# Three sums over experts unrolled, with weights read in place and a new order of units

## The edit

`expert_sum` no longer uses the engines' loop: each engine's work on all experts is written out. The copies to `w_s` and the biases' copies on GpSimd are gone, and TensorE and ScalarE read the weights and biases of each expert where the DMA put them. The one DMA of all weights becomes one DMA per expert, counted in lots with a semaphore each. TensorE issues the outputs of a half two units after the half's last unit, so units of the next expert stand between an expert's last unit and its last outputs. In `l0f` the shared expert (weight 1.0) comes first, and the first 8 units with the outputs that fall due among them stand on TensorE between the router's two rounds of transposes, while VectorE does its part of 7 units after every second round of the router.

```diff
--- before.py
+++ after.py
@@ -2409,8 +2409,7 @@
         token_attention(env, "l2a", d ** -0.5, tok, t["l2a_wo4"], causal=False)
-def expert_sum(env, tag, E, F, glu, router, weights, biases=None, route_n=0):
+def expert_sum(env, tag, E, F, glu, router, weights, biases=None, first=0, early=0):
@@ -2418,109 +2417,145 @@
     nc = env.nc
     FC = F // P
     cols = (2 if glu else 1) * F + FC * D
-    uses = 2 * FC
+    uses, LAG = 2 * FC, 2
+    order = [(first + i) % E for i in range(E)]
+    n_units = E * uses
+    lots = [(0, 1)] + [(a, min(a + 4, E)) for a in range(1, E, 4)]
+    lot_of = lambda e: next(i for i, (a, b) in enumerate(lots) if a <= e < b)
+    def outputs_due(v):
+        for e in range(E):
+            for hf in range(2):
+                at = e * uses + (hf + 1) * FC - 1 + LAG
+                if at == v or (v == n_units - 1 and at > v):
+                    yield e, hf
     with Phase(env, tag) as ph:
         w_all = ph.sb("w_all", [P, E, cols])
-        w_s = ph.sb("w_s", [P, cols])
         hid = ph.sb("hid", [P, 2, FC, BANK])
         act = ph.sb("act", [P, 2, BANK])
         gu = ph.ps("gu", [P, 2, 2, BANK])
         yo = ph.ps("yo", [P, 2, BANK])
         misc = ph.ps("misc", [P, 2, BANK])
         n = norm_buffers(ph, misc)
-        loaded, staged, used = ph.sem("loaded"), ph.sem("staged"), ph.sem("used")
+        loaded, b_loaded = [ph.sem(f"loaded{i}") for i in range(len(lots))], ph.sem("b_loaded")
         gu_full, act_ready, hid_ready = ph.sem("gu_full"), ph.sem("act_ready"), ph.sem("hid_ready")
         y_full, y_done = ph.sem("y_full"), ph.sem("y_done")
         w_ready, vec = ph.sem("w_ready"), ph.sem("vec")
         if biases is not None:
             b1_all = ph.sb("b1_all", [P, E])
-            b1_s = ph.sb("b1_s", [P, 1])
-        r = router(ph, misc, w_ready, loaded)
-        n_load = 1 + (biases is not None)
+        r = router(ph, misc, w_ready, b_loaded)
         with nc.Block() as block:
             @block.sync
             def _(eng):
                 r["sync"](eng)
                 if biases is not None:
-                    eng.dma_start(b1_all[:, :], biases).then_inc(loaded, 16)
-                eng.dma_start(w_all[:, :, :], weights).then_inc(loaded, 16)
+                    eng.dma_start(b1_all[:, :], biases).then_inc(b_loaded, 16)
+                for i, (a, b) in enumerate(lots):
+                    for e in sorted(order[a:b]):
+                        eng.dma_start(w_all[:, e, :], weights[:, e, :]).then_inc(loaded[i], 16)
             @block.gpsimd
             def _(eng):
-                eng.sem_inc(used, 1)
                 r["gpsimd"](eng)
-                eng.wait_ge(loaded, 16 * n_load)
-                with eng.Fori(0, E) as e:
-                    eng.wait_ge(used, e + 1)
-                    eng.tensor_copy(w_s[:, :], w_all[:, e, :]).then_inc(staged, 1)
-                    if biases is not None:
-                        eng.tensor_copy(b1_s[:, :], b1_all[:, bass.ds(e, 1)]).then_inc(staged, 1)
             @block.tensor
             def _(eng):
-                r["tensor"](eng)
-                with eng.Fori(0, E) as e:
-                    eng.wait_ge(staged, n_load * e + n_load)
-                    u = 0
-                    for hf in range(2):
+                def unit(v):
+                    e, u = divmod(v, uses)
+                    hf, c = divmod(u, FC)
+                    a, b = lots[lot_of(e)]
+                    if u == 0:
+                        eng.wait_ge(loaded[lot_of(e)], 16 * (b - a))
+                    if v >= 2:
+                        eng.wait_ge(hid_ready, v - 1)
+                    for k in range(2 if glu else 1):
+                        o = k * F + c * P
+                        mm = eng.matmul(gu[:, v % 2, k, :], w_all[:, order[e], o:o + P],
+                                        env.XT[:, hf * BANK:(hf + 1) * BANK], start=True, stop=True)
+                    mm.then_inc(gu_full, 1)
+                def output(e, hf):
+                    eng.wait_ge(hid_ready, e * uses + (hf + 1) * FC)
+                    if e > 0:
+                        eng.wait_ge(y_done, 8 * (e - 1) + 4 * hf + 4)
+                    for q in range(4):
                         for c in range(FC):
-                            if u >= 2:
-                                eng.wait_ge(hid_ready, e * uses + u - 1)
-                            for k in range(2 if glu else 1):
-                                mm = eng.matmul(gu[:, u % 2, k, :], w_s[:, k * F + c * P:k * F + (c + 1) * P],
-                                                env.XT[:, hf * BANK:(hf + 1) * BANK], start=True, stop=True)
-                            mm.then_inc(gu_full, 1)
-                            u += 1
-                    for hf in range(2):
-                        eng.wait_ge(hid_ready, e * uses + (hf + 1) * FC)
-                        for q in range(4):
-                            for c in range(FC):
-                                mm = eng.matmul(yo[:, hf, q * P:(q + 1) * P], hid[:, hf, c, q * P:(q + 1) * P],
-                                                w_s[:, cols - FC * D + c * D:cols - FC * D + (c + 1) * D],
-                                                start=(c == 0), stop=(c == FC - 1))
-                        mm.then_inc(y_full, 1)
-                    eng.wait_ge(y_done, 8 * e + 8)
-                    eng.sem_inc(used, 1)
+                            o = cols - FC * D + c * D
+                            mm = eng.matmul(yo[:, hf, q * P:(q + 1) * P], hid[:, hf, c, q * P:(q + 1) * P],
+                                            w_all[:, order[e], o:o + D], start=(c == 0), stop=(c == FC - 1))
+                    mm.then_inc(y_full, 1)
+                def steps():
+                    for v in range(n_units):
+                        unit(v)
+                        for e, hf in outputs_due(v):
+                            output(e, hf)
+                        yield
+                aside = steps()
+                r["tensor"](eng, aside, early + 1)
+                for _ in aside:
+                    pass
                 norm_tensor(ph, eng, n)
             @block.scalar
             def _(eng):
                 r["scalar"](eng)
-                with eng.Fori(0, E) as e:
-                    if biases is not None:
-                        eng.wait_ge(staged, 2 * e + 2)
-                    for u in range(uses):
-                        eng.wait_ge(gu_full, e * uses + u + 1)
+                if biases is not None:
+                    eng.wait_ge(b_loaded, 16)
+                for v in range(n_units):
+                    e, u = divmod(v, uses)
+                    hf, c = divmod(u, FC)
+                    eng.wait_ge(gu_full, v + 1)
+                    if glu:
+                        if v >= 2:
+                            eng.wait_ge(hid_ready, v - 1)
+                        eng.activation(act[:, v % 2, :], gu[:, v % 2, 0, :], ACT.Gelu).then_inc(act_ready, 1)
+                    else:
+                        if e > 0:
+                            eng.wait_ge(y_full, 2 * (e - 1) + hf + 1)
+                        eng.activation(hid[:, hf, c, :], gu[:, v % 2, 0, :], ACT.Relu,
+                                       bias=b1_all[:, order[e]:order[e] + 1]).then_inc(hid_ready, 1)
+                norm_scalar(ph, eng, n)
+            @block.vector
+            def _(eng):
+                chain = Chain(eng, vec)
+                def add(e, hf):
+                    eng.wait_ge(y_full, 2 * e + hf + 1)
+                    if e > 0:
+                        eng.wait_ge(y_done, 8 * (e - 1) + 4 * hf + 4)
+                    for q in range(4):
+                        tt = hf * 4 + q
+                        x = env.X[:, tt, :]
+                        eng.scalar_tensor_tensor(x, yo[:, hf, q * P:(q + 1) * P], r["w"][:, tt, order[e]:order[e] + 1],
+                                                 x, ALU.mult, ALU.add).then_inc(y_done, 1)
+                def steps():
+                    for v in range(n_units):
+                        e, u = divmod(v, uses)
+                        hf, c = divmod(u, FC)
                         if glu:
-                            if u >= 2:
-                                eng.wait_ge(hid_ready, e * uses + u - 1)
-                            eng.activation(act[:, u % 2, :], gu[:, u % 2, 0, :], ACT.Gelu).then_inc(act_ready, 1)
-                        else:
-                            eng.activation(hid[:, u // FC, u % FC, :], gu[:, u % 2, 0, :], ACT.Relu,
-                                           bias=b1_s[:, 0:1]).then_inc(hid_ready, 1)
-                norm_scalar(ph, eng, n)
-            @block.vector
-            def _(eng):
-                chain = Chain(eng, vec)
-                r["vector"](eng, chain)
+                            eng.wait_ge(act_ready, v + 1)
+                            if e > 0:
+                                eng.wait_ge(y_full, 2 * (e - 1) + hf + 1)
```

(38 more changed lines are left out.)

## What the kernel has to compute

```python
def _L0_ffn_ref(hidden_states, gate_w, Wg, Wu, Wd, Ws_g, Ws_u, Ws_d):     # e = 16, s = 1024
    cap = int(s * F_C / e)                                                # 128 tokens per expert
    scores = jax.nn.softmax(logits, axis=-1).transpose(0, 2, 1)
    topk_w, topk_idx = jax.lax.top_k(scores, cap)
    ...
    h = jax.nn.gelu(g, approximate=False) * u                             # 256 hidden
    eo = jnp.einsum('becf,edf->becd', h, Wd) * topk_w[..., None]
    ...
    shared = jnp.einsum('bsf,df->bsd', jax.nn.gelu(gs, approximate=False) * us, Ws_d)
    return out + shared

def _L1_ffn_ref(hidden_states, Wg, W1, W2):                               # 8 experts, 2 per token, gelu * gate, 256 hidden
    ...
def _L3_ffn_ref(x, W1, b1, W2, b2, Wg, bg):
    gate = jax.nn.softmax(jnp.einsum('bsd,de->bse', x, Wg) + bg, axis=-1)
    h = jax.nn.relu(jnp.einsum('bsd,edh->bseh', x, W1) + b1)              # 8 experts, 128 hidden
    y = jnp.einsum('bseh,eho->bseo', h, W2) + b2
    return jnp.einsum('bse,bseo->bso', gate, y)
```

## Where the time went without the edit

| what | value |
|---|---|
| time, median of 3 runs | 8261.68 us (8258.61 to 8270.13) |
| profiled execution: its own time | 8258.71 us |
| profiled execution: span of the trace | 8256.9 us |
| TensorE busy over the span | 7085.1 us (86%) |
| VectorE busy over the span | 5368.8 us (65%) |
| ScalarE busy over the span | 3438.1 us (42%) |
| GpSimd busy over the span | 3058.7 us (37%) |
| TensorE busy, 2180 to 2224 us (router of `l0f`) | 1.29 of 44 us, granted clock 0.50 |
| TensorE busy, 2224 to 2458 us (experts of `l0f`) | 194.21 of 234 us, granted clock 0.94 |
| TensorE busy, 3966 to 4076 us (experts of `l1f`) | 91.26 of 110 us, granted clock 0.95 |
| TensorE busy, 8192 to 8246 us (experts of `l3f`) | 37.07 of 54 us, granted clock 0.90 |

### Profiler output for the unedited kernel

How to read it: one execution, slowest core, us unless ns; L and a number is a source line. 1 busy time by engine, 2 the same in 40 slices (tenths; PEclk the granted TensorE clock), 3 DMA queues, 4 the chain that set the end, 5 groups by cost and what they waited for, 6 DMA issues and landing times. The chain is left out here.

```text
span 8256.9 us, 110776 instructions
## 1 busy us (share of the span) xinstructions
PE 7085.1 (86%) x38895; PEld 3121.9 (38%) x38895; DVE 5368.8 (65%) x8319; ACT 3438.1 (42%) x5970; POOL 3058.7 (37%) x2426
## 2 busy tenths in 40 slices
PE   7998899999678799999697999999999956676855
PEld 6786222222243343443322434443344321222344
DVE  4554888888434466666474666666666667888744
ACT  2332577777322244444253444444444421222421
POOL 1110000000000188888102888888888932000000
PEclk9998899999797899999898999999999977788956
DMA  1000000000000111010001110111011000000000
GB/s 34 2 2 9 10 9 8 7 9 4 33 1 10 28 30 43 14 42 1 20 7 28 30 43 17 41 30 43 27 30 38 5 11 3 1 0 0 0 4 12
DMA packets 64501, 141.19 MB, mean 17 GB/s; under 512 B 18265, under 2 KB 33057, under 8 KB 59394
## 3 DMA queue, kind: packets, MB, share of 16 engines
q1 hardware_dynamic: 63586, 134.00, 6.3%
q10 hardware_dynamic: 384, 0.39, 0.0%
HBM read 77.88 MB, written 33.95 MB: 14 GB/s over the span
## 5 line engine op out<-in xcount | busy, mean ns | idle before, releaser
L1043 POOL TENSOR_TENSOR l2x_acc<-l2x_acc,l2x_PR 128x512 f32<-128x512 f32 (+1 forms) x1430 | 1840.1, 1320 | 248.5 <-ACT l2x_PR L1282 243.7
L1282 ACT ACTIVATE l2x_PR<-l2x_ring_b 128x512 f32<-128x512 f32 x1632 | 910.6, 598 | 1040.9 <-PE l2x_ring_b L1155 1032.8
L1369 DVE TENSOR_REDUCE l2x_mx<-l2x_ring_a 128x1 f32<-128x1024 f32 x768 | 907.1, 1219 | 352.6 <-PE l2x_ring_a L1112 337.4
L1747 ACT ACTIVATE l0xs_PR<-l0xs_ring_b 128x512 f32<-128x512 f32 x1632 | 886.2, 596 | 436.5 <-PE l0xs_ring_b L1656 430.9
L1779 DVE TENSOR_REDUCE l0xs_mx<-l0xs_ring_a 128x1 f32<-128x1024 f32 x768 | 906.3, 1220 | 237.1 <-PE l0xs_ring_a L1627 231.2
L1043 POOL TENSOR_TENSOR l1x_acc<-l1x_acc,l1x_PR 128x512 f32<-128x512 f32 x710 | 914.4, 1322 | 120.6 <-ACT l1x_PR L1282 118.4
L1166 PE MATMUL l2x_oacc<-l2x_PR,l2x_V 128*64 128x512 f32 x3264 | 780.8, 603 | 0.0
L1282 ACT ACTIVATE l1x_PR<-l1x_ring_b 128x512 f32<-128x512 f32 x816 | 453.6, 598 | 542.8 <-PE l1x_ring_b L1155 538.8
L1155 PE MATMUL l2x_ring_b<-l2x_qb,l2x_kb_ones 66*128 66x512 f16 x1632 | 622.0, 381 | 0.0
L1154 PE MATMUL l2x_ring_b<-l2x_qa,l2x_ka 128*128 128x512 f16 x1632 | 621.0, 381 | 0.4 <-ACT l2x_PR L1282 0.4
L2456 POOL COPY l0f_w_s<-l0f_w_all 128x768 f32 x17 | 14.0, 822 | 1634.3 <-DMA l0f_w_all<-in_l0f_w 1391.9
(11 more groups left out here) (809 smaller groups left out, 11686.8 us busy)
## 6 DMA issues: line engine op xcount, KB each, us to landing
l2x_ka<-l2x_k_parts SPq DMA_DIRECT2D x28, 816.0 KB
l2x_k_parts<-l2x_stage SPq DMA_DIRECT2D x84, 256.0 KB
l2x_kb_ones<-l2x_k_parts SPq DMA_DIRECT2D x14, 816.0 KB
l1x_ka<-l1x_k_parts SPq DMA_DIRECT2D x12, 816.0 KB
l1x_k_parts<-l1x_stage SPq DMA_DIRECT2D x36, 256.0 KB
l0f_w_all<-in_l0f_w SPq DMA_DIRECT2D x1, 6528.0 KB, 18.3
l1x_kb_ones<-l1x_k_parts SPq DMA_DIRECT2D x6, 816.0 KB
l1x_ka<-l1x_stage SPq DMA_DIRECT2D x24, 128.0 KB
```

The source lines that it names most:

```text
L1043: eng.tensor_tensor(to, to, pr, ALU.add).then_inc(summed, 1)
L1282: eng.activation(PR[:, k % NP_, :], ring_b[:, k % RB, :], ACT.Exp, scale=scale).then_inc(e_ready, 1)
L1369: eng.tensor_reduce(m[:, tt, c:c + 1], slot[:, :], AX.X, ALU.max).then_inc(a_free, 1)
L1747: eng.activation(PR[:, k % NP_, :], ring_b[:, k % RB, :], ACT.Exp, scale=scale).then_inc(e_ready, 1)
```

## On the chip

The edit cost 33.7% of the run time.

The changed kernel takes 11063.69 us (median of 4 runs, 11039.89 to 11080.14), against 8265.9 us for the kernel before in the same runs: a ratio of 1.3374, 95% interval 1.3333 to 1.3415. The forecast was 8174 us.

A forecast was written before the change was run, and what follows sets the result against it. TensorE was taken to bound the sums over experts, standing idle between experts. Gaps of 38.6, 16.9 and 15.8 us plus 12.0 us at the router made 83.3 us saved, with 4 us added for the clock: 8174 us, range 8150 to 8197 us.

The forecast's parts named there:

- the frame of the sum: Whole kernel: gains in the three sums over experts, together 83.3 us, plus 4 us, taken off the old time.
- strongest way to slower: First two sums: the clock answers denser work with its lower level, 535 us instead of 328 us; chance of slower 0.04.
- The gap between experts: TensorE's idle round trip between experts closes: 2.41 us each in the first two sums, 2.25 us in the third.
- VectorE kept pace: Sums over experts: VectorE needs 5.5 us per expert against about 10.7 us on TensorE, so TensorE stays the bound.
- The work between the router's rounds: First sum's router: 19.6 us off TensorE's later work, 7.6 us more on VectorE, net gain 12.0 us.
- The gains: Three sums: 38.6 us of gaps plus 12.0 us at the router in the first, 16.9 us second, 15.8 us third.
- 4 us more for the clock: Sums over experts: a denser stream may meet fewer slow stretches like the first, where products took 9.92 us; 4 us.

## Afterwards

### Why the prediction was wrong

The main cause of the outcome: the change adds the shared expert to `X` first and the 16 others after it, where the kernel before added it last. That rounds the sum differently, and the last cross attention branches on data computed from it: it tests in each row of scores whether a rounded threshold falls between the 32nd and the 33rd value, and where one row's does not, an exact second way computes the whole attention again. The branch takes 2,890 us. The new order alone, put into the old loop with only the placing of the weights adapted to it, took 11187.05 us against 8286.08 us; the whole change with the old order (and so with 3 early units instead of 8 between the router's rounds) took 8184.42 us; the whole change with only those two tests left out took 8158.1 us.

- **The step that failed is the frame of the sum.** The forecast, 8174 us, took the old time and changed the three sums over experts in it, as if every other phase would do the same work; for a change of work in all other phases it put nothing, and gave no reason. The runs showed 2,890 us there. For such a sum to hold, the values handed on must be the same to the last bit, or no later branch may depend on them. The diff said that the order changes (`first=E`) and the program has the branch (`nc.If` on `fell_short`); the forecast looked at neither. Its strongest way to slower was TensorE's clock, at about 8,440 us.
- **That rival did not happen.** The forecast's way to slower was that denser work is answered with the lower clock. The mean granted clock in the first sum's experts rose from 0.94 to 0.98, and TensorE was busy 161.65 of 162 us there. The Trainium skill says of this (TensorE: Matmul & The Clock Gate, "What's actually happening") that "the default state is throttled, and activity releases the throttle"; in this sum the trace agrees, 0.98 in the denser stream, but not everywhere: the last section has a busy stretch at 0.50.
- **The gap between experts closed as forecast.** TensorE's 2.41 us of idle time per expert went, and an expert of the first sum takes 10.44 us instead of 13.12 us. VectorE kept pace: 68 products at 687 ns and 136 additions at 344 ns, the lengths that the forecast had used.
- **The work between the router's rounds came out near its price.** The forecast put 7.6 us more on VectorE for 7 products and 8 additions there. From the router's first transposes to its last, the stretch grew from 46.1 us (2176.6 to 2222.7) to 52.4 us (2200.0 to 2252.4), so by 6.3 us.
- **The gains were sized too small.** The three sums won 65.8, 22.3 and 21.1 us, together 109.2 us, where 50.6, 16.9 and 15.8 us were forecast, with 4 us more for the clock. The larger part of the difference is the clock. In the kernel before, the first products of seven of the first sum's 17 experts were long: 9.92 and 8.80 us in the first two, then 8.74 to 8.77 us in every third one from the fifth on, where the others took 7.13 us. One of these, and the view of stretches before it and in it (granted clock 1.00, then 0.81):

```profile
2280.60 8.77 PE L2471 MATMUL l0f_gu<-XT,l0f_w_s 128*128 128x512 f32 x16 [2.41 <-POOL l0f_w_s L2456]
...
2254.00:2280.60 26.60, 21.41 (x97) 13.21 (x97) 10.01 (x24) 7.34 (x10) 1.95 (x3) 1.00 0.00 0
2280.60:2289.20 8.60, 8.60 (x16) 3.71 (x17) 2.07 (x3) 1.79 (x3) 0.00 (x0) 0.81 0.00 0
```

TensorE had stood idle for 2.41 us before each of the last six, but also before experts that ran at the full clock. Together the seven cost 12.6 us. In the changed kernel only the first stretch behind the router is long, 6.31 us against 3.60 us, and from 2262 to 2415 us, with the rest of the experts, the granted clock is 1.00. That is 9.9 us in the first sum alone; counted the same way, the second and third sum won some 3 us each, so about 16 us where the forecast gave 4 us. The other part is the period of an expert (the time from its start to the start of the next), which fell by more than the idle time in the rows: from 13.12 to 10.44 us, 2.68 us instead of 2.41 us, and in the third sum from 6.20 us (8200.28 to 8206.48) to 2 x 1.75 = 3.50 us, 2.70 us instead of 2.25 us. Over the three sums that makes some 9 us; which waits it consists of was not isolated.
- **What the change is worth without the fallback:** with the shared expert still first and the others from 8 on (8 to 15, then 0 to 7), all else of the change kept, the kernel took 8162.18 us against 8291.11 us for the kernel before on the same chip, a ratio of 0.9845 (0.9801 to 0.9889). So it wins 1.1 to 2.0%, where the forecast's sum amounts to 1.1%: the way of the gain was right, its size too small.

Of five orders of the same sum (the old one, the changed one, and three more) only the changed one met the fallback. This fits a near tie in some row that one rounding meets and others miss. Neither `X` nor the scores were read out, so the rounding and the near tie are argued; that the order decides, and that these two tests call the fallback, is shown.

### What to carry to other kernels

Where a kernel branches on computed data, an edit that changes a rounding (the order of a sum, a fused operation, another type) can change which code runs: list the branches and what they depend on before summing durations, and compare the counts of instructions and the phases of two traces before explaining a difference. A test that sends everything to a slow way for one row in 4096 can make the time hang on how its input is rounded; either keep the order of earlier sums, or let the slow way redo only the part that failed (not tried here).

### What the runs showed of the hardware

**A stretch without changed code differs by 24 us from profile to profile.** The first attention's norm starts at 763.0 to 764.1 us in six of the eight profiles, but at 787.7 us in the changed kernel and at 787.9 us in the old loop with the new order. In the changed kernel's profile the granted clock from 300 to 400 us is 0.73, where the kernel before has 1.00 there with TensorE as busy (97.14 and 94.43 of 100 us):

```profile
300.00:400.00 100.00, 97.14 (x784) 82.93 (x783) 45.63 (x62) 27.52 (x28) 11.21 (x6) 0.73 0.00 1
```

This is a mean of both levels: from 330 to 380 us the granted clock is 0.50 (1.2 GHz), with TensorE busy 10.00 of every 10 us, and from 390 us on it is 1.00 (2.4 GHz) again. Between 320 and 330 us, where it fell, TensorE was busy 9.47 of 10 us, so this fall did not follow a long pause. In the old loop with the new order the clock is 1.00 up to 500 us and falls later (0.54 from 550 to 600 us).

No changed code runs ahead of this stretch. Both profiles that show it are, however, the two in which the fallback ran later on; whether that is more than chance the runs do not show. The 24 us are as large as the gain in the second or the third sum; a gain of that size is better read from its own stretch than from one run's total.

**In the loop the clock fell every third expert.** Both profiles of the loop (the kernel before, and the old loop with the new order) show first products of 8.7 to 8.8 us in place of 7.13 us in every third expert of the first sum, about 1.6 us more each time, behind the same 2.41 us of idle time that stands before every expert but the first. In all six profiles of the written-out code the granted clock is 1.00 from 2265 to 2390 us, with TensorE busy all of the 125 us. That the pause is the cause is argued from this, as no run changed the pause alone.
